# A four-layer graph network on one core: one-hot rows, columns and masks kept in DRAM and read back by later passes

## The diff under test

Columns are made in norm (by destination) and gcn1 (by source) only, hot rows in gcn1 (by destination, with the masks of 5 blocks beside them) and ten1 (by source) only. The passes that make them also store them to DRAM, group by group. The other passes load them into rings of four buffers, each load issued when the group that held the buffer was gathered or scattered. The loops go over four groups an iteration instead of two. The ten passes compute a mask for the four tiles gathered by matmul only. Loads and stores go on the SyncE queue. In place of the tiles `ring_row`, `hot_t`, `hot` (two buffers each) stand two rings, `columns` and `hots`. The diff, cut to its core:

```diff
+COLUMNS_OF = {"norm": 1, "gcn1": 0, "gcn2": 0, "rel1": 0, "rel2": 0, "ten1": 1, "ten2": 1, "edge": 0}
+HOTS_OF = {"gcn1": 1, "gcn2": 1, "rel1": 1, "rel2": 1, "ten1": 0, "ten2": 0, "edge": 1}
+MAKES_COLUMNS, MAKES_HOTS = ("norm", "gcn1"), ("gcn1", "ten1")
...
+RING = 4
+HOTS = G * P2
+HOT_ROW = HOTS + G * SUB * 2
...
+        columns_kept = nc.dram_tensor("columns_kept", (2, SLOT_GROUPS, P, G * EP), bf16, kind="Internal").ap()
+        hots_kept = nc.dram_tensor("hots_kept", (2, SLOT_GROUPS, EP, HOT_ROW), bf16, kind="Internal").ap()
...
-        hot_t = sb("hot_t", [EP, 2, G * EP], bf16)
-        hot = sb("hot", [EP, 2, G, P2], bf16)
+        columns = sb("columns", [EP, RING, G * EP], bf16)
+        hot_t, ring_row = columns[:, 0:2, :], columns[:, 2:4, :]
+
+        hots = sb("hots", [EP, RING, HOT_ROW], bf16)
...
+                def load_columns(b, n):
+                    sp.dma_start(columns[0:P, b, at], columns_kept[columns_of, bass.ds(n, 1), :, at].rearrange(
+                        "o p c -> (o p) c")).then_inc(columns_in[b], 16)
+
+                def load_hots(b, n):
+                    sp.dma_start(hots[:, b, 0:hot_cols], hots_kept[hots_of, bass.ds(n, 1), :, 0:hot_cols].rearrange(
+                        "o p c -> (o p) c")).then_inc(hots_in[b], 16)
+
+                def keep_columns(t, rows):
+                    sp.wait_ge(ot_ready, t.n + (q.columns_before + 1))
+                    sp.sem_inc(sp_begun, 1)
+                    if rows:
+                        row(t.s, t.n + 2)
+                    sp.dma_start(columns_kept[columns_of, bass.ds(t.n, 1), :, :].rearrange("o p c -> (o p) c"),
+                                 hot_t[0:P, t.s, :]).then_inc(columns_out[t.s], 16)
+
+                def keep_hots(t):
+                    sp.wait_ge(q.o_ready, t.n + 1)
...
+                    sp.dma_start(hots_kept[hots_of, bass.ds(t.n, 1), :, 0:hot_cols].rearrange("o p c -> (o p) c"),
+                                 hots[:, t.ring, 0:hot_cols]).then_inc(hots_out[t.ring], 16)
+
+                def next_columns(t):
+                    sp.wait_ge(q.gathered, t.n + 1)
+                    sp.sem_inc(sp_begun, 1)
+                    load_columns(t.ring, t.n + RING)
+
+                def next_hots(t):
+                    sp.wait_ge(q.scattered, t.n + (1 + RING))
+                    sp.sem_inc(sp_begun, 1)
+                    load_hots(t.ring, t.n + RING)
...
+                if name in MAKES_COLUMNS:
+                    pe.wait_ge(ot_ready, t.n + (q.columns_before + 1))
+                else:
+                    pe.wait_ge(columns_in[t.ring], t.lap * 16 + (q.loaded_before[t.ring] + 16))
...
+            def columns_of(q, t):
+
+                dve.wait_ge(row_in[t.s], t.half_lap * 16 + (q.rows_before + 16))
+
+                dve.wait_ge(columns_out[t.s], t.half_lap * 16 + q.stored_before[t.s])
+                V.tensor_scalar(hot_t[0:P, t.s, :], ring_row[0:P, t.s, :], row_next[0:P, :], None,
                                 ALU.is_equal).then_inc(ot_ready, 1)
...
                 elif name == "edge":
-                    dve.wait_ge(q.parts_ready, g + 1)
-                    five_masks(q, g, s)
-                    dve.wait_ge(q.gathered, g + 1)
...
-                    columns_of(q, name, g + 2, s, loads)
-                    hot_of(q, g, s, pair_d)
                     dve.wait_ge(q.t_read, 2 * g + 2)
```

More of the change, by code:

```diff
@@ L67, with __init__, after @@
 SUPER_STRIDE = 256
+RING = 4
+LAPS = LAST // RING
+HOTS = G * P2
+HOT_ROW = HOTS + G * SUB * 2
+class Turn:
+    def __init__(self, i, c):
+        whole = i is None
+        self.n = c if whole else i * RING + c
+        self.lap = c // RING if whole else i + c // RING
+        self.half_lap = c // 2 if whole else i * 2 + c // 2
+        self.ring, self.s = c % RING, c % 2
+        self.c, self.i = c, i
+    def after(self, k):
+        return Turn(self.i, self.c + k)
 def gnn_kernel(nc, x, src, dst, vec3, ea48t, ea8, etype, eweight, w1t, b1, w2t, b2, relw1, root1, relb1, relw2,
@@ L318, in gnn_kernel @@
         ot_ready = sem("ot_ready")
+        columns_in = [sem(f"columns_in{b}") for b in range(RING)]
+        hots_in = [sem(f"hots_in{b}") for b in range(RING)]
+        columns_out = [sem(f"columns_out{s}") for s in range(2)]
+        hots_out = [sem(f"hots_out{b}") for b in range(RING)]
         def tensor_pass(name):
@@ L324, in __init__ @@
             def __init__(self, name):
-                self.rows_before = PASSES.index(name) * 16 * (STEPS + 2)
-                self.columns_before = PASSES.index(name) * (LAST + 3)
+                earlier = PASSES[:PASSES.index(name)]
+                made = sum(e in MAKES_COLUMNS for e in earlier)
+                self.rows_before = made * 16 * (STEPS + 2)
+                self.columns_before = made * (LAST + 3)
+                self.stored_before = [16 + 16 * made * (STEPS + 2 - s) for s in range(2)]
+                loads = sum(e not in MAKES_COLUMNS for e in earlier)
+                self.loaded_before = [16 * loads * (LAPS + (2 if b < 2 else 1) - 1) for b in range(RING)]
+                loads = sum(e not in MAKES_HOTS + ("norm",) for e in earlier)
+                self.hots_before = [16 * loads * (LAPS + (b == 0)) for b in range(RING)]
+                made = sum(e in MAKES_HOTS for e in earlier)
+                self.hots_stored_before = [16 + 16 * made * (LAPS + (b == 0)) for b in range(RING)]
                 self.gathered = sem(f"{name}_gathered")
                 self.rows_read = sem(f"{name}_rows_read")
-                self.mask_ready = sem(f"{name}_mask_ready")
+                if name in ("norm", "gcn1") or tensor_pass(name):
+                    self.mask_ready = sem(f"{name}_mask_ready")
+                if name in MAKES_HOTS:
+                    self.o_ready = sem(f"{name}_o_ready")
                 if name != "norm":
-                    self.o_ready = sem(f"{name}_o_ready")
                     self.msg_ready = sem(f"{name}_msg_ready")
@@ L442, in _ @@
-                for s in range(2):
-                    row(s, s)
-                    if tensor_pass(name):
[L445 to L460, removed]
+                columns_of, makes_columns, makes_hots = COLUMNS_OF[name], name in MAKES_COLUMNS, name in MAKES_HOTS
+                hots_of = HOTS_OF.get(name)
+                at = slice(FETCHED * EP if tensor_pass(name) else 0, G * EP)
@@ new lines, in next_hidden @@
+                def next_hidden(t):
+                    sp.wait_ge(q.turned, t.n * 2 + 2)
+                    sp.sem_inc(sp_begun, 1)
+                    rows_of_hidden(t.s, t.n + 2)
+                if makes_columns:
+                    for s in range(2):
+                        row(s, s)
+                    for n in range(2):
+                        keep_columns(Turn(None, n), True)
+                    with sp.Fori(0, LAPS) as i:
+                        for k in range(RING):
+                            keep_columns(Turn(i, 2 + k), True)
+                            if makes_hots:
+                                keep_hots(Turn(i, k))
+                    keep_columns(Turn(None, BODIES + 1), False)
+                    if makes_hots:
+                        keep_hots(Turn(None, LAST))
+                    sp.wait_ge(row_in[1], q.rows_before + 16 * (STEPS + 2))
+                    for s in range(2):
+                        sp.wait_ge(columns_out[s], q.stored_before[s] + 16 * (STEPS + 2 - s))
+                    sp.wait_ge(q.gathered, BODIES + 1)
+                else:
+                    for n in range(RING):
+                        load_columns(n, n)
+                        if not makes_hots:
+                            load_hots(n, n)
+                        if tensor_pass(name) and n < 2:
+                            rows_of_hidden(n, n)
+                    for n in range(2):
+                        next_columns(Turn(None, n))
+                        if tensor_pass(name):
+                            next_hidden(Turn(None, n))
+                    with sp.Fori(0, LAPS - 1) as i:
+                        for k in range(RING):
+                            next_columns(Turn(i, 2 + k))
+                            if tensor_pass(name):
+                                next_hidden(Turn(i, 2 + k))
+                            if makes_hots:
+                                keep_hots(Turn(i, k))
+                            else:
+                                next_hots(Turn(i, k))
+                    if tensor_pass(name):
+                        for n in (LAST - 2, LAST - 1):
+                            next_hidden(Turn(None, n))
+                    if makes_hots:
+                        for n in range(LAST - RING, BODIES):
+                            keep_hots(Turn(None, n))
+                    else:
+                        next_hots(Turn(None, LAST - RING))
+                    sp.wait_ge(q.gathered, BODIES + 1)
+                    if tensor_pass(name):
+                        for s in range(2):
```

(133 more changed lines are left out.)

176 lines of the change are left out of this document (88 added, 88 removed).

## The program it belongs to

```python
x = layernorm(x + gcn(x, edge_index, edge_weight))       # 2 x: out[dst] += norm * (x @ W)[src]
x = layernorm(x + rgcn(x, edge_index, edge_type_8))      # 2 x: out[dst] += sum_r [type==r]/cnt * (x @ W_r)[src]
x = layernorm(x + tensor(x, edge_attr_48, edge_attr_3))  # 2 x: out[src] += msg(weights(edge), x[dst])
x = layernorm(x + nnconv(x, edge_attr_8))                # out[dst] += weights(edge) @ x[src]
```

## The kernel as it stood

| what | us |
|---|---|
| median of 3 runs | 8291.27 |
| the profiled execution, its own time | 8286.37 |
| its span | 8284.5 |
| TensorE matmul busy | 6274.9 (76%) |
| VectorE busy | 6180.4 (75%) |
| GpSimd busy | 3730.9 (45%) |
| mean share of the DMA queue of SyncE | 17.7%, 454.76 MB |

### Profiler output for the unedited kernel

The page is one execution under the profiler, slowest core; times in us unless marked ns, Lnnn a source line. Parts: engine busy times, 40 slices in busy tenths (PEclk is TensorE's granted clock), DMA queues, the critical chain, the costliest instruction groups (busy, mean ns, idle before and its releaser), DMA issues.

```text
span 8284.5 us, 159637 instructions
## 1 busy us (share of the span) xinstructions
PE 6274.9 (76%) x40157; PEld 4860.9 (59%) x40158; DVE 6180.4 (75%) x9947; ACT 654.8 (8%) x1273; POOL 3730.9 (45%) x5027
## 2 busy tenths in 40 slices
PE   5688882357777788878887888887999997666666
PEld 5577772235555466656665666665666665555555
DVE  7544444988778799989998888887888887555555
ACT  0122220000000000000000111110111111000000
POOL 0577772036656443434445666664444443222221
PEclk9655555555555555555557999997888876555555
DMA  7222227211111111101112222223222223000000
GB/s 283 70 90 90 89 91 83 84 74 59 58 57 59 44 40 40 40 35 41 40 41 61 66 68 65 65 68 60 64 65 63 66 63 50 23 23 23 23 23 22
DMA packets 608004, 511.57 MB, mean 62 GB/s; under 512 B 433767, under 2 KB 449648, under 8 KB 607850
## 3 DMA queue, kind: packets, MB, share of 16 engines
q1 hardware_dynamic: 549676, 454.76, 17.7%
q0 software_dynamic: 55552, 55.79, 3.8%
q10 hardware_dynamic: 2750, 0.69, 0.0%
HBM read 409.63 MB, written 101.45 MB: 62 GB/s over the span
## 4 chain that ended last, share of the span: by engine, by line
PE 45%; DVE 24%; issue 19%; POOL 7%; DVEq 2%; DMA 1%; SPq 1%; ACT 0%; POOLq 0%; ACTq 0%; PEldq 0%
PE ps L993 12%; PE ps L905 10%; PE ps L950 9%; POOL sorted_edges L498 7%; DVE work L1488 6%; PE ps L975 4%; PE ps L945 4%; DVE work L1617 3%; DVE tsum L1627 3%; DVE late L1573 3%; PE ps L962 2%; PE ps L983 1%; PE ps L758 1%; DVE hot L1204 1%; DVE hot_t L1468 1%
## 5 line engine op out<-in xcount | busy, mean ns | idle before, releaser
L521 POOL CAST late<-late 128x128 bf16<-128x128 f32 (+1 forms) x819 | 394.5, 482 | 2931.9 <-DVE late L1573 1012.3
L993 PE MATMUL ps<-wfc,work 97*128 97x320 f32 x3744 | 1374.0, 520 | 178.2 <-DVE work L1617 155.6
L993 PEld LDWEIGHTS ps<-wfc,work 97*128 97x128 f32 x3744 | 789.9, 221 | 524.8 <-DVE work L1617 189.6
L950 PE MATMUL ps<-work,hot 128*125 128x240 bf16 x3744 | 830.5, 399 | 271.4 <-DVE work L1488 141.0
L498 POOL DMA_INDIRECT sorted_edges<-record,ring_index x784 | 782.0, 997 | 491.0 <-issue 246.4
L1617 DVE TENSOR_TENSOR work<-ps,rows_d 128x640 f32<-128x640 f32 x936 | 748.1, 819 | 340.1 <-PE ps L993 323.2
L905 PE MATMUL ps<-table,hot_t 125*128 x5664 | 934.6, 281 | 76.7 <-DVE hot_t L1468 14.4
L950 PEld LDWEIGHTS ps<-work,hot 128*125 128x125 bf16 x3744 | 662.7, 214 | 336.8 <-issue 336.8
L905 PEld LDWEIGHTS ps<-table,hot_t 125*128 125x128 bf16 x5664 | 598.9, 109 | 421.5 <-issue 316.2
L1488 DVE TENSOR_TENSOR work<-late,hi_mask 128x1920 bf16<-128x1920 bf16 x585 | 746.4, 1276 | 4.6 <-POOL late L524 4.6
L534 POOL DMA_INDIRECT rows_d<-node_both,ring_node x476 | 457.2, 961 | 610.1 <-DVE ring_node L1495 456.7
(11 more groups left out here) (256 smaller groups left out, 10000.1 us busy)
## 6 DMA issues: line engine op xcount, KB each, us to landing
ring_row<-node_rows SPq DMA_DIRECT2D x960, 250.0 KB
record<-sorted_edges SPq DMA_DIRECT2D x240, 384.0 KB, 3.4
sorted_edges<-late SPq DMA_DIRECT2D x64, 840.0 KB, 21.4
ring_row<-bucket_rows SPq DMA_DIRECT2D x98, 250.0 KB
late<-in_ea48t SPq DMA_DIRECT2D x98, 192.0 KB, 3.3
sorted_edges<-record,ring_index POOLq DMA_INDIRECT x784, 2.2
arena<-sorted_edges SPq DMA_DIRECT2D x8, 960.0 KB, 20.1
rows_d<-node_scalars,ring_node POOLq DMA_INDIRECT x476, 2.7
```

Of the source, the lines that this page charges most:

```text
L950: last = nc.tensor.matmul(to, hot[:, s, j, 0:P], spread[:, s, j, :, :].rearrange("p h c -> p (h c)"), start=False, stop=False, skip_group_ ...
L993: last = nc.tensor.matmul(ps[:, 4 + 2 * (u % 2) + v, 0:W2], hidden[0:NH + 1, s, j * EP:(j + 1) * EP], w[:, :], start=True, stop=True)
```

## Timing with the edit

The kernel now needs 2.1% more time.

The changed kernel takes 8508.22 us, the median of four runs (8389.31 to 8545.85), against 8290.17 us before: slower by 218 us. The ratio is 1.0214, 95% interval 1.011 to 1.0318, so it is slower, but by 1 to 3%. Ratios here are taken without runs that lie more than 1.5% above the fastest of the same kernel (here that of 8545.85 us), so they differ from the quotient of the medians. The profiled execution took 8504.46 us with a span of 8502.6 us.

What follows compares the result with a forecast made beforehand. It took each pass's own loop, not one engine, to bound the kernel. Savings of 595 us (gcn2, rel, edge, ten1, ten2) less 25 us for stores and loads gave 8291 − 570 = 7720 us, range 7540 to 7900.

Steps and rivals of the forecast that it cites:

- The stores: Norm, gcn1 and starts of passes: storing about 256 KB (columns) and 278 KB (hots) a group, with later loads, costs 25 us.
- The strongest way to a slower end: SyncE queue carries only 100 GB/s: gcn1 7.8 us a group, gcn2 5.3, about 8400 us; slower given 0.05.
- Gcn2 and rel: Relieved VectorE leaves TensorE the limit at 3.2 and 5.2 us a group: 130 us less in gcn2, 270 in rel.
- The clock that was to rise with denser work: TensorE in gcn2 and rel: a higher granted clock would need less than 3.3 and 5.5 us a group.
- Ten2: Half-width columns, half the masks and hot rows go; VectorE waits for weight matmuls there, so 60 us less.
- Edge: Columns and hot rows stand serially between last PSUM read and reduction; removal saves 1.0 us a group, 115 us.
- Ten1: Only half-width columns and half the masks go; VectorE waits for weight matmuls there, so 20 us less.

## Afterwards

### Why the prediction was wrong

Forecast were 7720 us, 570 less than before; measured were 8508 us, 218 more.

- **The stores: counted as 25 us, they cost 306 us. This is the main cause of the measured outcome.** The step read "against that I set 25 us in norm, gcn1 and at the starts of passes"; it did not ask how many DMA engines carry a transfer. Columns (the one-hot matrices of the gather) are tiles of 125 rows. A load or store of 125 rows is carried by five of the 16 DMA engines: each ends with five 4-byte packets, and in the norm pass after the change the DMA share stops at 0.32, about 5/16. The row load and the new store of one group are 250 packets. In norm after the change these took 0.094 us each in the mean, on five engines 4.7 us a group, in a pass that took 3.05 us a group before. So the five engines became the limit: norm went from 354 to 552 us (4.76 us a group), gcn1 from 500 to 609. With the same transfers on 128 partitions, where the packets show sixteen engines, norm took 355.6 us, gcn1 495.2 us, and the whole kernel 8167 us (8050 to 8209) instead of 8508 (8389 to 8546). The Trainium skill, page "DMA: Bandwidth & Descriptors", section "Why a DMA increments its semaphore by 16 and not by 1", says that the number of engines is the largest one up to 16 that divides the slowest dimension on both sides. That gives 5 for 125 rows and 16 for 128, and the counts in these traces agree.
- **The strongest way to a slower end named the queue, but for the wrong reason and the wrong passes.** It said that the queue carries only 100 GB/s, priced gcn1 at 7.8 us a group and gcn2 at 5.3, and came to about 8400 us. Gcn1 took 5.25 us and gcn2 4.05, with 146 and 132 GB/s moved in 200 us of each, so that the total is near the measured one by luck. Norm, which had no price, ran at 110 GB/s and lost most. What was missed is that this is the speed of 125-row transfers and not of the queue (172 GB/s in norm with 128 rows): norm already moved 84 GB/s with one transfer a group, and two do not fit. The trace before could have told it: norm's DMA share of 0.22 there looks like room for four times as much, but over five engines it is 0.22 x 16 / 5 = 70% of what that transfer can use.
- **Gcn2 and rel: forecast 130 and 270 us less, measured 30 and 51.** The step was that TensorE "at its present speed" needs 3.3 us a group in gcn2 and 5.5 in rel, taken as 3.2 and 5.2. That was its busy time. Its list also has about 0.5 us a group of idle time in which it waits for no engine, between gather and scatter, where it reads the number of the stretch to which the scatter adds; the rest, about 0.4 us in gcn2, is in gaps too short for the profile to list as waits. With that reading left out on the base with 128-row transfers, and the scatter always adding to the first stretch, gcn2 fell from 4.05 to 3.47 us a group and rel from 6.13 to 5.53 (in rel with a higher clock as well). With the loads of the later passes left out instead, they stayed at 4.01 and 6.05. So TensorE, at 4.05 us, stood hardly behind VectorE's 4.31; relieving VectorE could give no more than the difference.
- **The clock that was to rise with denser work hardly did.** In rel it went from 0.60 to 0.65 in the stretches shown; only with the reading gone did it go to 0.75.
- **Ten2: forecast 60 us less, measured 91 more.** The step counted the work that VectorE sheds and left TensorE's pace as it was; but TensorE's granted clock fell from 0.81 to 0.72. With VectorE making the hot rows of ten2 again (0.7 us a group more work), on the base with 128-row transfers, the clock was 0.81 and ten2 took 1253 us instead of 1380 in the profiled runs. The loads are not needed for it: with all reloads left out, ten2 still fell to 11.9 us a group at 0.72 after some 27 groups. Why the shorter list of VectorE leads TensorE into that pattern was not settled.
- **Edge: forecast 115 us less, measured 97.** The serial argument held: columns and hot rows stood between the last read of PSUM and the reduction, and the period fell from 10.88 to 10.02 us in the median. The saving was 0.86 us a group, not 1.0.
- **Ten1: forecast 20 us less, measured 10.** It was mis-sized, but small.

### What to carry to other kernels

Before adding a transfer, ask how many engines carry it: count the closing packets of a like one in the trace, and divide its share of the DMA engines by that number and not by 16. Here three more rows of padding, which no computation reads, were worth 310 us in the two passes that store columns.

Before taking work off the busier of two engines, lay out the other's whole period, idle time without a waiter included: that is how far the gain can go. If TensorE's clock moves between its two levels in a stage, price the stage at the granted clock of either, since less work elsewhere can leave it with the lower one.

### What the runs showed of the hardware

- 125-row transfers of 2048-byte rows ran on five engines, at 110 GB/s when back to back: in norm after the change their packets filled the time of the five. 128-row transfers ran on sixteen, with 172 GB/s in the same pass, where the queue no longer set the pace.
- Ten2 has two ways of running with the same instructions. In one run the first 18 or so groups took 10.3 us each at a granted clock of 0.92 to 0.94, and the rest 11.9 to 12.0 us at 0.71 to 0.72 (row loads alone on 128 partitions). Shares between 0.5, which is 1.2 GHz, and 1, which is 2.4 GHz, are a mix of the two levels. A profile was taken of only one run of each kernel, so that the wide spread of runs with loaded hot rows (8389 to 8546 and 8050 to 8209 us) comes from this was argued and not shown. It fits that the fastest run of either kernel had the highest mean granted clock (0.660 where the other three had 0.639 or 0.640; 0.661 where they had 0.642 to 0.649).
- Reading one number ahead of a dynamically addressed scatter, and addressing by it, cost TensorE 0.58 us a group in gcn2, at a granted clock of 0.50.
